# Tokens stored as the partitions hold them, two banks for the last layer's rows, two engines for the last store

### What is the reference?

```python
def ffn(x):                       # weights w are -1, 0, 1; s are row scales
    h = silu(tlin(x, w1, s1)) * tlin(x, w2, s2)          # 128 -> 512
    h = gelu(tlin(h, h1, sh1)); h = gelu(tlin(h, h2, sh2))   # 512 -> 512, twice
    return tlin(h, w3, s3)                               # 512 -> 128
def attn(x):
    x = x + linear_attention(layernorm(x, g1, b1))       # 16 heads of 64, causal cumulative sum of K V
    return x + gelu(layernorm(x, g2, b2) @ Wf1) @ Wf2
x = x + 0.5 * ffn(layernorm(x))
x = x + attn(layernorm(x))
x = x + 0.5 * ffn(layernorm(x))
```

### Which lines change?

Three things. The token inputs and the output lie in memory as the partitions hold them: partition p's four groups of 128 features are one row of 2,048 bytes, where before each group of 512 bytes lay apart (the host reorders). The last layer's rows of R go to two PSUM banks, one for each 128 tokens, and VectorE scales each by an operation of its own, with one addition for both. The store of R is split: 128 tokens issued by SyncE, 128 by ScalarE.

```diff
 # SyncE
-    sp.dma_start(x_tok[u][:, :, :], t[name].rearrange("(q p) d -> p q d", p=P)).then_inc(in_x[u], 16)
+    sp.dma_start(x_tok[u][:, :, :], t[name].rearrange("p (q d) -> p q d", d=D)).then_inc(in_x[u], 16)
...
-            for U in "LR":
-                sp.wait_ge(*done("added", ("W3", U)))
-                sp.dma_start(out.rearrange("(q p) d -> p q d", p=P)[:, half_tokens(U), :], x_tok[1][:, half_tokens(U), :])\
-                    .then_inc(out_done, 16)
-            sp.wait_ge(out_done, 32)
+            sp.wait_ge(*done("added", ("W3", "L")))
+            sp.dma_start(out.rearrange("p (q d) -> p q d", d=D)[:, half_tokens("L"), :], x_tok[1][:, half_tokens("L"), :]).then_inc(out_done, 16)
+
+            sp.wait_ge(*done("last_added", "last_added"))
+            sp.dma_start(out.rearrange("p (q d) -> p q d", d=D)[:, 2, :], x_tok[1][:, 2, :]).then_inc(out_done, 16)
+            sp.wait_ge(out_done, 48)
 # TensorE, last_by_tokens
-                job = ("W3", U)
-                b = use(job, HALF)
-                for k in range(KT):
+                rows = [use(("W3", q), P) for q in (2, 3)]
+                for k in range(KT - 1):
...
                         for q in range(2):
-                            ins = nc.tensor.matmul(b[:, q * P:(q + 1) * P], x[:, k, q * P:(q + 1) * P], w[:, cols], start=(k == 0 and j == 0 and q == 0),
-                                                   stop=(k == KT - 1 and j == terms - 1), skip_group_check=True)
-                ins.then_inc(*finished(job))
+                            nc.tensor.matmul(rows[q], x[:, k, q * P:(q + 1) * P], w[:, cols], start=(k == 0 and j == 0), stop=False)
+                k = KT - 1
+                cols = slice(W3 + k * P, W3 + (k + 1) * P)
+                pe.wait_ge(*done("gelu_hi", ("H2", U, k)))
+                for x, w in ((hi, wh), (hi, wl))[:terms - 1]:
+                    for q in range(2):
+                        nc.tensor.matmul(rows[q], x[:, k, q * P:(q + 1) * P], w[:, cols], start=False, stop=False)
+                pe.wait_ge(*done(low_by(("H2", U, k)), ("H2", U, k)))
+                for q in range(2):
+                    nc.tensor.matmul(rows[q], lo[:, k, q * P:(q + 1) * P], wh[:, cols], start=False, stop=True).then_inc(*finished(("W3", q + 2)))
 # ScalarE, at its end
+            act.wait_ge(*done("last_added", "last_added"))
+            nc.scalar.dma_start(out.rearrange("p (q d) -> p q d", d=D)[:, 3, :], x_tok[1][:, 3, :]).then_inc(out_done, 16)
 # VectorE, in place of added("W3", "R")
+            def last_added():
+                for q in (2, 3):
+                    dve.wait_ge(*done("pe_last", ("W3", q)))
+                    nc.vector.tensor_tensor(scaled_rows[:, q - 2, :], bank(("W3", q), P), s3_row[:, :], ALU.mult).then_inc(*step("scaled_rows", q))
+                dve.wait_ge(*done("scaled_rows", 3))
+                nc.vector.tensor_tensor(x_tok[1][:, 2:4, :], scaled_rows[:, :, :], x_tok[1][:, 2:4, :], ALU.add).then_inc(*step("last_added", "last_added"))
```

More of the change, by code:

```diff
@@ L24 @@
 CORES = 8
+TILES = 4
 class Signal:
@@ L45, in build_kernel @@
 def build_kernel(nc, t, out):
-    OWN, D = t["x_own"].shape
+    OWN, D = TILES * P, t["x_own"].shape[1] // TILES
     FH = t["plain"].shape[1] // 2
@@ L55, in build_kernel @@
     HALF = OWN // 2
-    assert D == P and OWN == 512 and FH == 512 and H == 16 and t["x_prefix"].shape == (OWN, D)
+    assert D == P and OWN == 512 and FH == 512 and H == 16 and t["x_prefix"].shape == (P, NCH * D)
     W1, W2, H1, H2, W3 = 0, P, 2 * FH, 2 * FH + KT * FH, 2 * FH + 2 * KT * FH
@@ L232, in place_last @@
         def place_last(kind, U, bank=None):
-            place((kind, U), turn() if bank is None else bank, "added" if (kind, U) == ("W3", "R") else "rows", (kind, U))
+            place((kind, U), turn() if bank is None else bank, "rows", (kind, U))
         def place_back(kind, U, bank):
@@ L345, in build_kernel @@
         place_hidden("H2", "R")
-        place_last("W3", "R")
+        for q in (2, 3):
+            place(("W3", q), turn(), "scaled_rows", q)
         HIDDEN = ("H1", "H2", "F1")
@@ L420, in build_kernel @@
         signal("low_dve", [j for j in made if low_by(j) == "low_dve"])
-        signal("rows", [j for j in jobs if j[0] in ("W3", "F2") and j != ("W3", "R")])
-        signal("added", [j[1:] for j in of("back")] + [("W3", "R")])
-        signal("scaled_rows", ["scaled_rows"])
+        signal("rows", [j for j in jobs if j[0] in ("W3", "F2") and j[1] not in (2, 3)])
+        signal("added", [j[1:] for j in of("back")])
+        signal("scaled_rows", (2, 3))
+        signal("last_added", ["last_added"])
         signal("exp", phis)
@@ L1290, in added @@
                 dst_ = x_tok[SLOT[U]][:, :, :] if U in "AB" else x_tok[1][:, half_tokens(U), :]
[L1291 to L1299, removed]
+                dve.wait_ge(*done("pe_back", ("back", kind, U)))
+                src = bank(("back", kind, U), WIDTH[U]).rearrange("p (q d) -> p q d", d=D)
                 if kind == "F2":
@@ L1482, in _ @@
             low_hidden("H2", "R")
-            added("W3", "R")
+            last_added()
         @block.gpsimd
@@ L1612 @@
         b, half = divmod(core, halves)
-        arrays = dict(shared, x_prefix=x[b, 0:own], x_own=x[b, half * own:(half + 1) * own], role=np.full((P, 1), half, np.float32))
+        arrays = dict(shared, x_prefix=by_partition(x[b, 0:own]), x_own=by_partition(x[b, half * own:(half + 1) * own]), role=np.full((P, 1), half, np.float32))
         maps.append({f"in_{name}": np.ascontiguousarray(a) for name, a in arrays.items()})
@@ L1617 @@
     args = {name[3:]: nc.dram_tensor(name, a.shape, mybir.dt.from_np(a.dtype), kind="ExternalInput").ap() for name, a in maps[0].items()}
-    out = nc.dram_tensor("out_0", (own, x.shape[2]), mybir.dt.from_np(x.dtype), kind="ExternalOutput").ap()
+    out = nc.dram_tensor("out_0", (P, own // P * x.shape[2]), mybir.dt.from_np(x.dtype), kind="ExternalOutput").ap()
     build_kernel(nc, args, out)
     got = run_bass_kernel_spmd(nc, maps, core_ids=list(range(CORES)))
-    return np.stack([got.results[core]["out_0"] for core in range(CORES)]).reshape(x.shape)
+    tokens = [got.results[core]["out_0"].reshape(P, -1, x.shape[2]).transpose(1, 0, 2) for core in range(CORES)]
+    return np.stack(tokens).reshape(x.shape)
```

### What did one profiled run look like?

One profiled execution on the slowest core, in us unless ns is written; L12 is line 12 of the kernel. 1 busy time (PEld: TensorE's weight loads), 2 busy tenths in 40 slices (PEclk: granted clock), 3 DMA queues, 4 the chain that ended last, 5 costly groups with the idle time before them and its releaser, 6 DMA issues.

```text
span 176.7 us, 4177 instructions; the slowest of 8 cores (175.0 to 176.7 us)
## 1 busy us (share of the span) xinstructions
PE 165.1 (93%) x1642; PEld 140.2 (79%) x1642; DVE 123.7 (70%) x259; ACT 120.0 (68%) x238; POOL 67.8 (38%) x68
## 2 busy tenths in 40 slices
PE   6889999999999989999899999999999999979991
PEld 6878778888778767878688889988998888968991
DVE  0899999999566959846959776746488586348222
ACT  3168769697957599577998366359962169677870
POOL 2446699999557405034300000003330145354330
PEclk9999999999999999999999999999999999999999
DMA  5899920000000000000354403402300000000101
GB/s 110 219 306 306 354 93 0 0 2 0 4 0 0 0 0 0 4 0 4 84 128 105 107 7 88 99 0 49 79 0 4 0 6 0 0 0 0 33 2 33
DMA packets 7204, 9.83 MB, mean 56 GB/s; under 512 B 912, under 2 KB 4624, under 8 KB 7184
## 3 DMA queue, kind: packets, MB, share of 16 engines
q1 hardware_dynamic: 7184, 9.55, 19.9%
HBM read 6.11 MB, written 0.26 MB: 36 GB/s over the span
## 4 chain that ended last, share of the span: by engine, by line
PE 67%; DVE 13%; ACT 9%; issue 4%; DMA 2%; POOL 2%; ACTq 0%
PE banks L651 20%; PE banks L604 11%; PE banks L618 8%; PE banks L739 6%; PE banks L597 6%; PE banks L782 4%; PE banks L800 4%; PE banks L821 3%; DMA x_tok<-in_x_prefix 2%; PE banks L706 2%; PE banks L592 1%; DVE nh L1205 1%; PE banks L675 1%; POOL ee L1522 1%; ACT ee L1008 1%
## 5 line engine op out<-in xcount | busy, mean ns | idle before, releaser
L1515 POOL TENSOR_TENSOR alB<-fullAB,ahB 128x512 fp32r<-128x512 f32 x12 | 18.5, 1556 | 6.2 <-ACT ahB L995 4.5
L1515 POOL TENSOR_TENSOR alA<-fullAB,ahA 128x512 fp32r<-128x512 f32 x10 | 17.9, 1809 | 3.5 <-DVE ahA L1272 2.1
L1008 ACT ACTIVATE ee<-banks 128x512 f32<-128x512 f32 x24 | 14.6, 610 | 6.8 <-PE banks L604 4.7
L994 ACT ACTIVATE fullAB<-banks,sc 128x512 f32<-128x512 f32 x16 | 11.1, 691 | 6.4 <-PE banks L651 6.4
L1317 DVE SCALAR_TENSOR_TENSOR kt<-ee,rr 128x512 f32<-128x512 f32 x16 | 10.7, 688 | 5.2 <-ACT rr L1010 5.2
L604 PE MATMUL banks<-wah,nh 128*128 128x512 f32 x32 | 13.2, 414 | 0.5 <-DVE nl L1207 0.3
L739 PEld LDWEIGHTS banks<-vt,kt 64*64 64x64 f32 (+1 forms) x352 | 11.6, 135 | 2.5 <-issue 1.8
L739 PE MATMUL banks<-vt,kt 64*64 64x65 f32 (+1 forms) x352 | 12.9, 221 | 0.3 <-ACT vs L1035 0.3
L1515 POOL TENSOR_TENSOR alL<-fullLR,ahL 128x256 fp32r<-128x256 f32 x12 | 8.8, 731 | 11.5 <-ACT ahL L995 9.0
L1503 POOL TENSOR_TENSOR root_fL<-spread_fL,power 128x2 f32<-128x2 f32 x1 | 0.7, 725 | 32.4 <-DVE spread_fL L1183 32.4
L651 PE MATMUL banks<-ahB,wh 128*128 128x512 f32 x32 | 12.9, 403 | 0.2 <-POOL alB L1515 0.2
(11 more groups left out here) (215 smaller groups left out, 503.2 us busy)
## 6 DMA issues: line engine op xcount, KB each, us to landing
vs<-vt SPq DMA_DIRECT2D x16, 130.0 KB, 2.4
w_raw<-in_ternary SPq DMA_DIRECT2D x4, 512.0 KB, 9.2
a_raw<-in_attn SPq DMA_DIRECT2D x4, 512.0 KB, 13.9
w_raw<-in_ternary SPq DMA_DIRECT2D x3, 256.0 KB, 6.3
qo<-qf SPq DMA_DIRECT2D x3, 256.0 KB, 3.2
f_raw<-in_plain SPq DMA_DIRECT2D x1, 512.0 KB, 15.8
x_tok<-in_x_prefix SPq DMA_DIRECT2D x1, 256.0 KB, 4.1
x_tok<-in_x_own SPq DMA_DIRECT2D x1, 256.0 KB, 4.5
```

The source lines that it names most:

```text
L994: nc.scalar.activation(kept_full(job), src, ACT.Gelu, **scale).then_inc(*step("gelu_full", job))
L1008: nc.scalar.activation(ee[k % NE][:, :], bank(job), ACT.Exp).then_inc(*step("exp", job))
L1515: nc.gpsimd.tensor_tensor(al[U][dst(kind)][:, m, :], kept_full(job), ah[U][dst(kind)][:, m, :].bitcast(F32), ALU.subtract).then_inc(*step( ...
```

### How fast was the old version?

| | |
|---|---|
| median of 3 runs | 178.41 us |
| profiled execution, its own time | 178.52 us |
| span of its slowest core (4) | 176.7 us |
| spans of the 8 cores | 175.0 to 176.7 us |
| granted TensorE clock, all cores | 0.993 to 1.000 |
| PE busy | 165.1 us (93%) |
| DVE, ACT, POOL busy | 123.7, 120.0, 67.8 us |
| chain that ended last | PE 67%, DVE 13%, ACT 9%, issue 4%, DMA 2%, POOL 2% |

### What was predicted before the run?

The prediction took the chain of waits at both ends (the prefix load first) to bound the kernel, with TensorE nearly always limiting between. Sum: 178.41 - 0.45 - 0.05 - 0.1 = 177.8 us, range 177.3 to 178.4.

### What happened to the run time?

Change in run time: -0.22%.

The changed kernel takes 178.00 us (median of 12 runs) against 178.39 us before: ratio 0.9978, 95% interval 0.9968 to 0.9987, or 0.39 us less (0.23 to 0.57).

The account below looks back on a forecast made before the run.

Parts of the forecast that it names:

- 0.45 us from the loads: Start: prefix tokens loaded in rows of 2,048 bytes instead of 512 let TensorE's transposes of A begin a likely 0.45 us earlier.
- 0.05 us from the two banks: End: first scaling may start about 0.1 us earlier, but two shorter operations take somewhat longer than one; 0.05 us expected.
- 0.1 us from the split store: End: a 128 KB store lands in 1.9 us, mostly fixed; two 64 KB stores side by side should save 0.1 us.
- an earlier landing of 0.4 to 0.9 us: Start: estimate of how much sooner the prefix load, landing 4.12 us after issue, would land with the longer rows.
- Everything hangs on the prefix load: Start: VectorE's statistics wait for the prefix load, issued at 0.79 us; through normalised A they release the transposes at 8.91.
- own tokens are off the chain: Start: the load of the core's own tokens was taken not to lie on the chain of waits; no gain counted.
- A cap of 0.6 us by the unread transposes: Start: TensorE's unread transposes end at 8.31 us, so the transposes of A, at 8.91, can move 0.6 us at most.
- Kept to the end: Middle: TensorE nearly always limits after the start, so what is won there should be kept to the end.
- its way to a loss: Both ends: prefix load's 4.12 us mostly fixed latency, and ScalarE's store landing some 0.3 us later; then 178.7 us.

### Why was the prediction right, and where its sum was not?

It forecast 177.8 us (177.3 to 178.4) from three gains: 0.45 us from the loads, 0.05 us from the two banks, 0.1 us from the split store. Measured were 178.00 us, 0.39 us less than before (0.23 to 0.57).

**The main cause is the loads of the tokens in rows of 2,048 bytes.** With that alone changed the kernel took 177.92 us against 178.37 (ratio 0.9977, 0.9965 to 0.9989), as much as the whole change; with that alone put back it took 178.32 against 178.37. With rows cut to 256 bytes it took 178.94. The change also alters the order of the tokens in memory, and that does not bring the gain: the new order with rows of 512 bytes, spare bytes between them, took 178.59 us against 178.18. So it is the length of the rows that pays. But the count of rows alone does not fix the time, as 512 rows of 512 bytes cost 0.26% more in the new order with gaps than in the old one. There the first load held SyncE 0.25 us longer (0.68 us, before: 0.43) and the second was issued that much later; the rest is open, and so is whether the order or the gaps do it.

**Size of that term.** The prediction said 0.45 us; the run with the loads alone gives 0.45 (178.37 less 177.92), within an interval of 0.20 to 0.62. That the size came out so well is partly luck. The prediction took an earlier landing of 0.4 to 0.9 us from the slowest core and had no row for it. In the mean of the cores the prefix load landed 0.15 us earlier (3.45 and 3.30 us). What fell was the late end of the spread, and the metric is the slowest core. The latest start of the statistics of A was 4.93 us before and 4.53 after; it was 4.78 with the loads put back, and 4.33, 4.05 and 4.55 in three more kernels with the long rows. TensorE's first product, on the core where it comes last, moved from 11.06 to 10.66 us, close to the measured gain. The page "DMA: Bandwidth & Descriptors" of the Trainium skill, section "Specifications", puts the smallest transfer for line rate at 512 bytes. The rows before were that long, and rows of 2,048 bytes still made the kernel 0.2% faster; rows of 256 bytes, below that size, made it 0.29% slower than before.

**"Everything hangs on the prefix load", and "own tokens are off the chain".** True of the slowest core that it read, too simple for the kernel. The normalised A comes after the statistics of B on VectorE, so the own tokens, issued second, can be the gate too: with the loads put back, they landed 4.98 us after their issue on core 6 and the statistics of B began at 6.29 us. They gain from longer rows as well: their landing fell from 3.95 to 3.54 us in the mean of the cores.

**"A cap of 0.6 us by the unread transposes."** TensorE runs 38 transposes that nobody reads until the tokens are there, and the prediction had them end too late for more than 0.6 us to be won. There is such a cap, but not one number read from one core: before, they ended between 7.29 and 8.79 us by core. After the change they end the chain of the slowest core, and in two more kernels with the long rows the core with the latest first product (10.84 us) had waited for them until 8.90 us. What the cap costs stays open: with 31 instead of 38 the kernel took 177.96 us against 178.37, no better than the change itself, but on three of its cores TensorE then stood still once near 93 us, which no other kernel shows.

**Kept to the end.** Right: from the first product to the last matmul, 161.95 us in the mean of the cores before and after.

**Two banks, 0.05 us.** Right by the traces: from the end of the last matmul to the end of the addition 0.91 us before, 0.86 after, and 0.86 or 0.87 in each kernel with two banks. It is too small for the time to show.

**The step that failed: "two stores of 64 KB issued side by side should save 0.1 us".** They saved nothing. From the addition to the end it is 2.58 us with one store before the change and 2.59 with two after it. With the change's other parts kept and one store of 128 KB it is 2.42 us and the ratio 0.9981 (0.9969 to 0.9992), which cannot be told from the 0.9978 of two. Half the bytes made a store hardly shorter: in the kernel after, SyncE's half landed in 1.6 to 1.8 us by core, against 1.9 to 2.0 before for the stores of 128 KB (the median of L's and R's). And ScalarE's half, which has to land too, took 2.0 to 2.2 us. That is the later landing that the prediction feared in its way to a loss; what it named beside it, a load that does not move, did not come. The Trainium skill agrees on the page "DMA: Bandwidth & Descriptors", section "Issuing engines are not separate DMA queues": issuing from several engines saves only the time to issue. With this term at zero, the prediction would have been 177.9 us.

### What carries over to other kernels?

A load that the first engine waits for is worth laying out so that each partition reads one long run; the host's reordering is not part of the device time. Check that the gain comes to the slowest core, as the mean may hardly move. Splitting a small last store over two engines brought nothing here, where half the bytes took nearly as long to land. Where a time is the worst of eight cores, read the start on all eight before a cap or a gate is named. And a change that only takes work away can come with a stop elsewhere, as in the kernel with seven transposes fewer: compare the stretches behind it.

### What did the runs show of the hardware that was not expected?

- The same 38 unread transposes take 5.70 to 7.33 us, by core and kernel. The granted clock is shown as 1.00 throughout, but their pace rises from 6 to 8 a microsecond to 10 to 12, at a moment that differs by core. Windows of the kernel after for that line, core 3, then core 6 (us, PE busy and count, PEld, PEclk, DMA share, GB/s):

```profile
5.00:6.00 1.00, 1.00 (x8) 1.00 (x7) 1.00 0.42 100
6.00:7.00 1.00, 1.00 (x12) 1.00 (x11) 1.00 0.78 198
```

```profile
6.00:7.00 1.00, 1.00 (x7) 1.00 (x6) 1.00 0.61 160
7.00:8.00 1.00, 1.00 (x10) 1.00 (x9) 1.00 0.92 312
```

- The form of a load changes how long its issue holds SyncE: 0.38 us with rows of 2,048 bytes, 0.43 with 512 in the old order, 0.68 with 512 in the new order with gaps, for the same bytes. The count of rows does not set it, as 1,024 rows of 256 bytes in the old kind of order took 0.43 us too. A longer issue delays every load behind it. Before, then after:

```profile
0.79 0.43 SPq L537 DMA_DIRECT2D x_tok<-in_x_prefix  x1
```

```profile
0.79 0.38 SPq L541 DMA_DIRECT2D x_tok<-in_x_prefix  x1
```

- For rows of 512 bytes, three in four of them starting off a multiple of 256 bytes, the time is not to be told from that of aligned ones: ratios 1.0028 (1.0018 to 1.0037) and 1.0026 (1.0016 to 1.0036).
- A store of 64 KB that ScalarE issues lands later than one that SyncE issues at the same moment: after 1.9 to 2.4 us against 1.6 to 1.8, on every core of the six kernels with both.
